# A sparse two-layer graph network: the tile order of one node group, and later output stores in layer 1

### What does this kernel compute?

```python
h = relu(layernorm(x))
# layer 0: attention over the neighbours, 8 heads, then an MLP on every node
Wh = einsum('nf,hfd->hnd', h, W)
e  = leaky_relu((Wh*a1).sum(-1)[:, :, None] + (Wh*a2).sum(-1)[:, None, :], 0.2)
att = softmax(where(adj > 0, e, NEG))
enc = elu(att @ Wh)                      # heads side by side: 512 wide
x = x + relu(relu(relu(enc@W1.T+b1)@W2.T+b2)@W3.T+b3)@W4.T + b4
# layer 1: scores of 10000 given pairs that are edges, zero on other edges, 1e-7 on the diagonal
h = relu(layernorm(x))
scores[:, sub, obj] = ((h[sub]@Wq.T+bq) * (h[obj]@Wk.T+bk)).per_head_sum / 8
attn = softmax(where(adj, scores, -inf)).mean over heads
x = x + attn @ h
```

### Which lines change?

The second group (tiles 16 to 31) is placed in falling order of slots behind its narrowest tile: 1, 15, 8, 7, 6, 6, 5, 5, 4, 4, 4, 3, 3, 3, 2, 2; the first group keeps its order. This holds in both layers, and the device's own placement arithmetic is changed with it. In layer 1 GpSimd issues no output scatter before it has gathered tile 7 of the order, then up to two scatters behind each tile's gathers, never nearer than three tiles behind. The loads of saved x rows on the sync queue are issued four tiles later relative to the score loads. The ring, its 37 rows and the three output buffers stay.

```diff
--- before.py
+++ after.py
@@ -37,8 +37,8 @@
 GT = TILES // GROUPS
 GN = GT * P
 SORTED_CAPS = (15, 8, 7, 6, 6, 5, 5, 4, 4, 4, 3, 3, 3, 2, 2, 1)
-PLACE = tuple(min(2 * s + 1, 2 * GT - 2 - 2 * s) for s in range(GT))
-CAPS = tuple(SORTED_CAPS[PLACE.index(i)] for i in range(GT))
+PLACE = (tuple(min(2 * s + 1, 2 * GT - 2 - 2 * s) for s in range(GT)), tuple((s + 1) % GT for s in range(GT)))
+CAPS = tuple(SORTED_CAPS[PLACE[g].index(i)] for g in range(GROUPS) for i in range(GT))
 NCLASS = SLOTS + 1
 RECW = SLOTS + 1
 NATW = SLOTS + 3
@@ -61,7 +61,7 @@
 
 
 def caps(s):
-    return CAPS[s % GT]
+    return CAPS[s]
 
 
 def loads(s):
@@ -979,7 +979,7 @@
             fetched = 0
             for n in range(QUADS):
                 load_scores(n)
-                while fetched < AWAY and SEQ.index(fetched + XS) < n * QUAD + 1:
+                while fetched < AWAY and SEQ.index(fetched + XS) < n * QUAD - 3:
                     fetch_x2(fetched)
                     fetched += 1
             for n in range(3):
@@ -1114,6 +1114,9 @@
                                      out_sb[s % 3], None,
                                      bounds_check=N - 1, oob_is_err=False).then_inc(out_stored[s % 3], 16)
 
+
+
+            put_out = 0
             for s in range(TILES):
                 gather_late(s)
                 if s == 2:
@@ -1121,9 +1124,12 @@
                     pool.wait_ge(score_zeroed, 16 * 8)
                     g.indirect_dma_start(score_dram, bass.IndirectOffsetOnAxis(ap=hit_dst[:, 0:1], axis=0), hit_att[:],
                                          None, bounds_check=N * SLOTS - 1, oob_is_err=False).then_inc(hit_stored, 16)
-                if s >= 3:
-                    scatter_out(s - 3)
-            for s in range(TILES - 3, TILES):
+                if s >= 7:
+                    for _ in range(2):
+                        if put_out <= s - 3:
+                            scatter_out(put_out)
+                            put_out += 1
+            for s in range(put_out, TILES):
                 scatter_out(s)
             for n in range(3):
                 pool.wait_ge(out_stored[n], 16 * len(range(n, TILES, 3)))
@@ -1596,9 +1602,14 @@
                 seq(v.tensor_scalar(rank_lo, rank_i, P - 1, None, ALU.bitwise_and))
                 link(v.tensor_scalar(rank_hi, rank_i, 7, None, ALU.logical_shift_right))
 
-                link(v.tensor_scalar(place_end, rank_hi, -2.0, float(2 * GT - 2), ALU.mult, ALU.add))
-                link(v.tensor_scalar(place, rank_hi, 2.0, 1.0, ALU.mult, ALU.add))
-                link(v.tensor_tensor(place, place, place_end, ALU.min))
+                if n == 0:
+                    link(v.tensor_scalar(place_end, rank_hi, -2.0, float(2 * GT - 2), ALU.mult, ALU.add))
+                    link(v.tensor_scalar(place, rank_hi, 2.0, 1.0, ALU.mult, ALU.add))
+                    link(v.tensor_tensor(place, place, place_end, ALU.min))
+                else:
+                    link(v.tensor_scalar(place, rank_hi, 1.0, None, ALU.add))
+                    link(v.tensor_scalar(place_end, place, float(GT), float(-GT), ALU.is_ge, ALU.mult))
+                    link(v.tensor_tensor(place, place, place_end, ALU.add))
                 if n == 0:
                     link(v.scalar_tensor_tensor(out=node[:, group(0), SLOTS + 2], in0=place, scalar=float(P), in1=rank_lo,
                                                 op0=ALU.mult, op1=ALU.add))
```

### What does the profiler show before the change?

The page is one execution under the profiler, slowest core; times in us unless marked ns, Lnnn a source line. Parts: engine busy times, 40 slices in busy tenths (PEclk is TensorE's granted clock), DMA queues, the critical chain, the costliest instruction groups (busy, mean ns, idle before and its releaser), DMA issues. The chain is left out here.

```text
span 900.3 us, 8413 instructions
## 1 busy us (share of the span) xinstructions
PE 602.6 (67%) x2112; PEld 330.6 (37%) x2112; DVE 595.3 (66%) x1615; ACT 287.7 (32%) x622; POOL 566.1 (63%) x556
## 2 busy tenths in 40 slices
PE   3987774768641355799488898962375686629783
PEld 3554442434321353555155555421122232214231
DVE  4589999799996665899489999760370533522421
ACT  4576555446620011334134454440110111110110
POOL 7888760042077777777777775145457777777772
PEclk9999996889985587999699999995786988968887
DMA  9999999979987948787888886036444667755662
GB/s 306 293 349 345 347 346 390 385 245 363 358 311 215 190 134 293 210 233 230 248 245 269 252 243 206 36 118 223 139 118 118 198 210 242 233 173 178 181 183 89
DMA packets 103959, 212.64 MB, mean 236 GB/s; under 512 B 26098, under 2 KB 27887, under 8 KB 103906
## 3 DMA queue, kind: packets, MB, share of 16 engines
q0 software_dynamic: 37760, 106.96, 41.0%
q1 hardware_dynamic: 59474, 96.39, 32.1%
q10 hardware_dynamic: 6672, 8.69, 2.8%
HBM read 187.25 MB, written 31.58 MB: 243 GB/s over the span
## 5 line engine op out<-in xcount | busy, mean ns | idle before, releaser
L1061 POOL DMA_INDIRECT arena<-table,idx_all x188 | 187.9, 1000 | 58.3 <-issue 55.8
L1452 PE MATMUL bank<-arena 128*128 128x512 f32 x312 | 163.1, 685 | 90.4 <-DMA arena<-table,idx_all 69.9
L1107 POOL DMA_INDIRECT arena<-table,idx_all x156 | 157.0, 1006 | 47.6 <-issue 46.1
L1534 DVE FIND_INDEX8 arena<-ones,arena 128x8 uint32<-128x520 f32 x256 | 177.5, 694 | 0.0
L1335 PE MATMUL bank<-arena 128*128 128x512 f32 x256 | 131.2, 660 | 37.3 <-ACT arena L1144 37.3
L1452 PEld LDWEIGHTS bank<-arena 128*128 128x128 f32 x312 | 66.8, 220 | 186.7 <-issue 152.9
L1376 PE MATMUL bank<-ident,arena 128*128 128x128 f32 x752 | 94.1, 285 | 52.1 <-DVE arena L1656 52.1
L1017 POOL DMA_INDIRECT pair_adj<-in_adj_dram,pair_idx x80 | 102.0, 1275 | 25.7 <-issue 24.5
L1376 PEld LDWEIGHTS bank<-ident,arena 128*128 128x128 f32 x752 | 88.1, 148 | 72.4 <-DVE arena L1656 67.1
L1841 DVE TENSOR_TENSOR bank<-bank,x_all 128x512 f32<-128x512 f32 x32 | 22.3, 696 | 129.9 <-PE bank L1452 129.8
L1656 DVE TENSOR_TENSOR arena<-arena,bank 128x2048 f32<-128x2048 f32 (+8 forms) x32 | 105.2, 3287 | 1.1
(11 more groups left out here) (223 smaller groups left out, 799.1 us busy)
## 6 DMA issues: line engine op xcount, KB each, us to landing
arena<-in_adj_dram SPq DMA_DIRECT2D x31, 2048.0 KB, 16.1
table<-arena ACTq DMA_DIRECT2D x32, 265.0 KB
x_all<-in_x_dram SPq DMA_DIRECT2D x32, 256.0 KB, 12.6
arena<-table,idx_all POOLq DMA_INDIRECT x344, 3.9
table<-arena SPq DMA_DIRECT2D x16, 256.0 KB, 4.1
x_dram<-x_all SPq DMA_DIRECT2D x12, 256.0 KB, 4.1
x_all<-x_dram SPq DMA_DIRECT2D x12, 256.0 KB, 3.7
arena<-in_adj_dram SPq DMA_DIRECT2D x2, 1024.0 KB, 7.0
```

The source lines that it names most:

```text
L1061: g.indirect_dma_start(ring[:, at + k, :], None, table0, bass.IndirectOffsetOnAxis(ap=idx_all[:, s, column:column + 1], axis=0), bounds_ch ...
L1107: g.indirect_dma_start(ring[:, RING1[j] + k, 0:D], None, table1, bass.IndirectOffsetOnAxis(ap=idx_all[:, t, k:k + 1], axis=0), bounds_chec ...
L1452: last = mm(bank[j % 4][:], edge_diag[j % 2][:, k, :], ring[:, RING1[j] + k, 0:D], start=(k == 0), stop=(k == caps(t) - 1))
L1534: found_at = v.max_index(found[u][:, g, :], ones8[:], adj_sb[b][:, g, :])
```

### How fast was the old version?

| what | before |
|---|---|
| median of 3 runs | 904.6 us (899.86 to 905.01) |
| the profiled execution's own time | 902.04 us |
| its span | 900.3 us |
| TensorE busy | 602.6 us, 67% |
| VectorE busy | 595.3 us, 66% |
| GpSimd busy | 566.1 us, 63% |
| ScalarE busy | 287.7 us, 32% |
| gathers of layer 0 (L1061) | 188, 187.9 us |
| gathers of layer 1 (L1107) | 156, 157.0 us |
| output scatters (L1113) | 32, 32.8 us |
| mean granted TensorE clock | 0.864 of full speed |

### What was expected?

GpSimd's back-to-back indirect DMA issues and its idle time were taken to set the end, with VectorE binding layer 0's last tiles. 904.6 + 3 (layer 0) + 4 (layer 1) = 911, less slack: 910 us, range 899 to 918.

### Did it help?

Change in run time: +1.3%.

| what | before | after |
|---|---|---|
| median | 903.95 us (4 runs, 899.86 to 905.01) | 914.41 us (4 runs, 913.18 to 917.02) |
| ratio to before | 1 | 1.0131, 95% interval 1.0112 to 1.0150 |
| profiled execution's own time, span | 902.04, 900.3 us | 914.68, 913.0 us |
| TensorE, VectorE, GpSimd busy | 602.6, 595.3, 566.1 us | 599.5, 592.9, 566.5 us |
| mean granted TensorE clock | 0.864 | 0.844 |

No engine has more work, and the lower mean granted clock is not the cause: the falling order alone was as slow with 0.858 granted (914.58 us), and runs of the kernel before at 0.850 to 0.854 took 901.3 to 908.0 us.

What follows compares the result with a forecast made beforehand.

Steps and rivals of the forecast that it cites:

- two main terms: End of layer 0, bound by VectorE: +3 us; start of layer 1, GpSimd idle 20 us against 15.7: +4 us.
- the sum: Whole kernel: 904.6 + 3 + 4 = 911, less a little for slack in the landings, gives 910 us.
- The falling order makes VectorE the limit at the end of layer 0: Layer 0, tiles 26 to 31: VectorE needs 34.9 us where GpSimd's issues need 29.9; +3 us after some is given back.
- of which the lighter last tile gives back some 2: End of layer 0: of VectorE's 5 us lateness the lighter last tile recovers some 2, leaving +3 us.
- The stores held back until tile 7 move GpSimd's idle time instead of removing it: Layer 1: 15.7 us idle ahead of the first stores goes, 20 us comes at tile 8's gathers; +4 us.
- The earlier score loads relieve VectorE, which is not what bounds layer 1: Layer 1: issuing score loads earlier helps only VectorE, which is not the limit there; no size was given.
- The other side: Layer 1: 15-slot tile starts as early as before, tile 8 idle under 5 us, some 11 us gained: 895 us; faster 0.15.

### Why was the prediction right in its two main terms and too low in the sum?

The kernel went from 903.95 to 914.41 us, 1.3% slower; 910 us had been forecast, in a range of 899 to 918, with no change by 1% as the likeliest case (0.52) and slower by over 1% at 0.33; it was the latter that came. **The main cause is the falling order of the second group's tiles:** alone it takes 914.2 us against 902.7 beside it, as much as the whole change. The later stores with the later loads of x rows, alone on the old order, take 895.4 us, 7.3 us faster. On the falling order they bring nothing: they take away three waits of GpSimd (13.91, 1.87 and 3.78 us, together 19.56) and make one of 19.57 us.

- **The falling order makes VectorE the limit at the end of layer 0: right, but under-sized at 3 us; it measured 4.7.** With its narrow tiles last VectorE needs 6.7 us (3 slots) and 6.0 (2 slots) a tile, where 7.0 and 6.4 had been forecast, against 6.5 and 5.2 us of GpSimd's issues. The last tile's exponents were forecast 5 us late and came 5.6 us late, measured from the last gather, and that agreement is in part luck: over the last five tiles VectorE lost 3.7 us (33.7 against 30.0) and not 5 (34.9 against 29.9), and the other 1.9 us of lag were there before them. The step that failed is the one after it, "of which the lighter last tile gives back some 2": about half a us came back, so the pairs' rows were gathered 4.7 us later. That VectorE is the cause was tested by leaving one operation of 0.7 us out of every tile: the falling order's delay at the exponents fell from 4.5 to 1.15 us, and at the pairs' rows from 3.9 to 1.4.
- **The stores held back until tile 7 move GpSimd's idle time instead of removing it: right, 20 us forecast against 15.7, measured 19.57 against 15.66.** There are three output buffers, so the fourth output waits for the first store, the 15-slot tile's weights wait behind that output, and the ring rows for tile 8 wait for that tile. The forecast placed the tile's start at 694 and the idle time's end at 708.5 with the delay of layer 0 not counted in; they came at 697.4 and 712.9, 3.4 and 4.4 us later, where layer 0 was 4.7 us late. With the first store allowed two tiles earlier and nothing else changed, the wait was gone and the kernel took 894.7 us, 8 us less than the kernel before beside it. The first store was forecast to be issued at 686 and landed near 690, 4 us; the output behind it started 2.85 us after the issue (691.04 to 693.89). The Trainium skill (DMA: Bandwidth & Descriptors, section "Anatomy of one DMA — SWDGE (gpsimd) path") has a DMA of GpSimd take about 2.0 us and its bytes over 436 GB/s, which is 2.6 us for 256 KB by an estimate from that page. The trace agrees for the stores, which landed 2.8 us (the first two) and 2.7 us (the last) behind their issue; it does not for the gathers of layer 1, also 256 KB each, with a median of 3.7 us over the 87 from 640 to 800 us.
- **"The earlier score loads relieve VectorE, which is not what bounds layer 1": wrong for the falling order, as far as the traces tell.** With the old, later score loads the falling order has VectorE wait 4.57 us for scores between the narrowest tiles, and GpSimd loses 3.78 us there; in the changed kernel VectorE waits for scores only once, 6.9 us for the very first. This is read from the two traces; the score loads were not changed by themselves. With the drain below, it accounts for the falling order alone taking 914.2 us where 908.7 had been expected.
- **What the sum left out: 4.1 us behind the last store.** GpSimd's drain, its last instruction, took 8639 ns in place of 4637, and the other engines wait for it at the program's end. This shows in all five kernels with the falling order and in none of the five with the old one. One wait more in the old order, one less in the falling order, and the output buffers' new addresses in the old order left it as it was. Its cause is open; that it goes with the order is shown.
- **The other side.** The 895 us forecast for that case rested on the 15-slot tile starting as early as before (685.9 us) and under 5 us of waiting at tile 8. Neither came about here. With the stores from tile 5 on both did: the tile started at 675.2 us, there was no wait, and the time was 894.7 us.

Between the two profiled executions the terms are 4.7 (layer 0) + 3.9 (idle time) + 4.1 (drain) = 12.7 us; the medians are 10.5 us apart. The forecast of 910 us missed the median by 4.4 us, about what the drain is.

### What carries over to other kernels?

When an engine stops issuing stores early to run ahead with loads, count the output buffers first: output n + 1 waits for the first store, and whatever stands behind that output in program order waits too, down to the buffers the loads need. Here, with three output buffers and the wide tiles side by side, holding the stores back for eight tiles cost 19.57 us in one place, and for six tiles nothing. What counts is the loads in these tiles and not their number: with wide and narrow tiles in turn, eight tiles cost 8.5 us and still paid.

Where two engines are nearly in balance, the order of uneven work decides who is last. Narrow tiles last made VectorE the limit, whose time falls less with the slots (from 6.7 to 6.0 us) than that of GpSimd's issues (from 6.5 to 5.2 us). Wide and narrow tiles in turn were the faster at that point.

### What did the runs show of the hardware?

- GpSimd's drain at the program's end is neither short nor constant: 4637 ns in five kernels, 8639 ns in five others, the same to the nanosecond within each set, where the other engines' drains took 47 to 81 ns. The Trainium skill (VectorE: DVE Perf Modes, section "The DRAIN you can't avoid") puts the runtime's drains at a program's start and end at about 12 ns on all five engines. All five last drains of these traces were longer; whether they are the runtime's or the kernel's own (the profile puts them to line 154 of the kernel) no run here shows.
- An indirect DMA costs GpSimd 1.30 us from issue to issue (1.00 busy, 0.30 between), whether it gathers or stores 128 rows of about 2 KB, in both layers; a few were busy for up to 1.5 us.
